# P times V with plain fp32 operands, two heads in two 64-column tiles of the array

## The chip, the cores and the metric

One Trainium2 chip; the program runs on 1 core of it. A core has five engines with queues of their own: TensorE (PE, with its weight loads shown apart as PEld), VectorE (DVE), ScalarE (ACT), GpSimd (POOL) and SyncE (SP, which issues the DMAs here). The metric is the device time of one execution in microseconds (us), the median of several runs.

## The reference, cut to what matters

A conditioning layer, then one transformer layer with a mixture of experts, on x of 4 sequences of 256 tokens and 256 channels, all in fp32. The part that the change touches is attention: 32 query heads of 64 channels share 8 heads of keys and values, four to one.

```
q = (h @ wq).reshape(B, S, NHEADS, HEAD_DIM)      # B, S = 4, 256; 32 heads of 64
k = (h @ wk).reshape(B, S, KVHEADS, HEAD_DIM)     # 8 heads
v = (h @ wv).reshape(B, S, KVHEADS, HEAD_DIM)
q, k = _rope(q, k)
scores = einsum('bqhd,bkhd->bhqk', q, k) / sqrt(HEAD_DIM), causal mask
attn = softmax(scores, -1)
o = einsum('bhqk,bkhd->bqhd', attn, v)            # P times V: the product that is changed
x = x + o @ wo
```

After it come a norm, a router that takes 4 of 16 experts, and the 16 experts, each computed for all tokens.

## The kernel before, in words

Every fp32 product is made of three products of rounded parts: an operand is split into hi (the value rounded to the type fp32r) and lo (the rest), and `three` (L284 to L288) issues hi x hi, hi x lo and lo x hi into one accumulation. The split of a result that lies in PSUM takes two instructions: ACT copies it to the hi tile (the write rounds it), then DVE subtracts hi from the PSUM value into the lo tile.

Attention runs in 32 steps: for each of the 8 groups g of heads, the 4 sequences b. A step handles four query heads as two pairs p = 0, 1. The order on each engine is written out by hand in a function `step` for that engine, with semaphores between the engines; g runs through a hardware loop for all but the first and last group. A step overlaps three stages of three sequences:

- on PE, in this order: scores of pair 0 (L369, and the mask by a bf16 product, L372); the q, k, v projection of the next sequence (`proj`, L286 to L288 on hT); transposes of pair 1's probabilities of the sequence before (`probT`, L384); P times V of pair 0 of the sequence before (`value`, L286 to L288 on pT and v); scores of pair 1; transposes of the next q and k (`qkT`, L348 and L351); the output projection of two sequences back (`output`, on oT); `value` of pair 1; `probT` of pair 0.
- on DVE: the row maxima (nmax, L840), the rope products (`columns`: rc and rs_, L817 and L818), 1/sum (rinv, L847), and the lo halves: v_lo (L824), pT_lo (L851), oT_lo (L858), qT_lo and kT_lo (L831, L833); the residual (y, L865).
- on ACT: the exponentials (prob, L622) and the hi halves: v_hi (L646), pT_hi (L630), oT_hi (L639), qT_hi and kT_hi (L653, L654).
- on POOL, which can't read PSUM: the rope sums (rot, L1051 and L1053), prob times rinv (L1062), and a quarter of the weight split for the next group (L996 to L1016; in the last group the first experts' weights instead).

What PE waits for at the places that matter here: `scores` waits until the exponentials of the pair before have read the two score banks (exp_set); `qkT` waits for the rope sums on POOL (rope_add) and for the split of v (vl_set); `probT` for the normalised probabilities and for the transposed pair before to have left PSUM; `value` for the split of the transposed probabilities, pT; `output` for oT_lo.

`value` takes a pair of heads at once. v is stored twice side by side, so that the stationary tile is 128 keys by 2 x 64 columns, and the moving operand holds the transposed probabilities of both heads: the first 128 keys against all 256 queries of each head (512 columns), the other 128 keys against the last 128 queries (256 columns). Three products each, 6 matmuls per pair. Every product computes both heads' columns on both halves of the partitions; of the result, head h is read at partitions 64h to 64h + 63 and columns 256h to 256h + 255, in one instruction per head (L637 to L640 and L856 to L860).

After the last step the rest of the pipeline drains without a projection to fill it, the norms of the second half begin, and then the experts run in a loop of their own.

Of the kernel before, what the change touches and what calls it, by code (L numbers as in the profile page):

```python
# [25 lines left out]
P = 128  # L26
# [16 lines left out]
def build(nc, small, w3, w2c, b2, xT, xn, rope, mask, attw, expw, out):  # L43
    with ExitStack() as outer:
        def sem(name):
            return outer.enter_context(nc.semaphore(name))
# [37 lines left out]
        kT_lo = keep("kT_lo", [P, S], F32R)  # L84
        v_hi = keep("v_hi", [P, B, 2, 2, HD], F32R)
        v_lo = keep("v_lo", [P, B, 2, 2, HD], F32R)
        prob = keep("prob", [P, 2, 2, 3 * P])
        pT_hi = keep("pT_hi", [P, 2, 2, 3 * P], F32R)
        pT_lo = keep("pT_lo", [P, 2, 2, 3 * P], F32R)
        nmax = keep("nmax", [P, 2, 2, 2])  # L90
# [83 lines left out]
        rope_mul = sem("rope_mul")  # L174
        vh_set = sem("vh_set")
        vl_set = sem("vl_set")
        rope_add = sem("rope_add")
# [8 lines left out]
        pT_ps = sem("pT_ps")  # L186
        pTh_set = sem("pTh_set")
        pTl_set = sem("pTl_set")
        pv_ps = sem("pv_ps")
# [93 lines left out]
        def _(pe):  # L283
# [58 lines left out]
            def qkT(g, b):  # L342
                i = 4 * g + b
                pe.wait_ge(rope_add, i + 1)
                pe.wait_ge(vl_set, i + 1)
                for p in range(2):
                    for t in range(2):
                        pe.transpose(psum[:, QT, p * S + t * P:p * S + (t + 1) * P],  # L348
                                     rot[:, t, p * P:(p + 1) * P], ident)
                for t in range(2):  # L350
                    mm = pe.transpose(psum[:, PJ, t * P:(t + 1) * P], rot[:, t, 2 * P:3 * P], ident)  # L351
                mm.then_inc(qkT_ps, 1)
# [23 lines left out]
            def probT(g, b, p):  # L376
                m = 2 * (4 * g + b) + p
                pe.wait_ge(norm_set, m + 1)
                wait(pe, pTl_set, m)
                if isinstance(g, int) and m == 0:  # L380
                    pe.wait_ge(hl_set, B)
                for h in range(2):
                    for blk in range(3):
                        mm = pe.transpose(psum[:, PT_BANK + h, blk * P:(blk + 1) * P],  # L384
                                          prob[:, p, h, blk * P:(blk + 1) * P], ident)
                mm.then_inc(pT_ps, 1)

            def value(g, b, p):

                m = 2 * (4 * g + b) + p  # L390
                pe.wait_ge(pTl_set, m + 1)
                wait(pe, ol_set, m)
                pv = psum[:, PV, :].rearrange("p (h s) -> p h s", h=2)
                for kt in range(2):
                    pt = slice(2 * kt * P, 2 * kt * P + S - kt * P)
                    mm = three(pv[:, :, kt * P:S],
                               v_hi[:, b, kt, :, :].rearrange("p a e -> p (a e)"),
                               v_lo[:, b, kt, :, :].rearrange("p a e -> p (a e)"),
                               pT_hi[:, p, :, pt], pT_lo[:, p, :, pt], kt == 0, kt == 1)
                mm.then_inc(pv_ps, 1)  # L400
# [137 lines left out]
        def _(act):  # L538
# [86 lines left out]

            def probT_hi(g, b, p):
                m = 2 * (4 * g + b) + p
                act.wait_ge(pT_ps, m + 1)
                wait(act, pv_ps, m - 1)
                act.activation(pT_hi[:, p, :, :], psum[:, PT_BANK:PT_BANK + 2, 0:3 * P], ACT.Copy)\  # L630
                   .then_inc(pTh_set, 1)

            def value_hi(g, b, p):
                i = 4 * g + b
                act.wait_ge(pv_ps, 2 * i + p + 1)
                wait(act, wo_ps, i - 1)
                for h in range(2):  # L637
                    r = slice(h * HD, (h + 1) * HD)
                    ins = act.activation(oT_hi[r, b % 2, p, :], psum[r, PV, h * S:(h + 1) * S], ACT.Copy)  # L639
                ins.then_inc(oh_set, 1)  # L640

            def values_hi(g, b):
                i = 4 * g + b
                act.wait_ge(rope_mul, 2 * i + 2)
                for t in range(2):
                    ins = act.activation(v_hi[:, b, t, :, :],  # L646
                                         psum[:, PJ + t, None, ROT:QKV].to_broadcast([P, 2, HD]), ACT.Copy)
                ins.then_inc(vh_set, 1)

# [9 lines left out]

            values_hi(0, 0)  # L660
            qk_hi(0, 0)
# [3 lines left out]
            def step(g, b, has1, has2, more):  # L665
                prv = before(g, b)
                exps(g, b, 0)
                if more:
                    values_hi(*after(g, b))
                if has1:  # L670
                    probT_hi(*prv, 1)
                    value_hi(*prv, 0)
# [5 lines left out]
                if has1:  # L678
                    value_hi(*prv, 1)
                probT_hi(g, b, 0)  # L680

            run_steps(act, step)
            root(4)
            probT_hi(KV - 1, B - 1, 1)
            value_hi(KV - 1, B - 1, 0)
# [39 lines left out]
        def _(dve):  # L725
# [94 lines left out]

            def values_lo(g, b):
                dve.wait_ge(vh_set, 4 * g + b + 1)
                for t in range(2):
                    ins = dve.tensor_tensor(v_lo[:, b, t, :, :],  # L824
                                            psum[:, PJ + t, None, ROT:QKV].to_broadcast([P, 2, HD]),
                                            v_hi[:, b, t, :, :].bitcast(F32), ALU.subtract)
                ins.then_inc(vl_set, 1)

            def qk_lo(g, b):
# [18 lines left out]

            def probT_lo(g, b, p):
                dve.wait_ge(pTh_set, 2 * (4 * g + b) + p + 1)  # L850
                dve.tensor_tensor(pT_lo[:, p, :, :], psum[:, PT_BANK:PT_BANK + 2, 0:3 * P],  # L851
                                  pT_hi[:, p, :, :].bitcast(F32), ALU.subtract).then_inc(pTl_set, 1)

            def value_lo(g, b, p):
                dve.wait_ge(oh_set, 2 * (4 * g + b) + p + 1)
                for h in range(2):  # L856
                    r = slice(h * HD, (h + 1) * HD)
                    ins = dve.tensor_tensor(oT_lo[r, b % 2, p, :], psum[r, PV, h * S:(h + 1) * S],  # L858
                                            oT_hi[r, b % 2, p, :].bitcast(F32), ALU.subtract)
                ins.then_inc(ol_set, 1)  # L860

# [7 lines left out]
            columns(0, 0, 1)  # L869
            values_lo(0, 0)  # L870
            norm_lo(1)
# [5 lines left out]
            def step(g, b, has1, has2, more):  # L877
# [5 lines left out]
                inverse(g, b, 0)  # L883
                if more:
                    values_lo(*nxt)
                if has1:
                    probT_lo(*prv, 1)
                    value_lo(*prv, 0)
# [6 lines left out]
                if has1:  # L895
                    value_lo(*prv, 1)
                probT_lo(g, b, 0)

            run_steps(dve, step)
            normed(4)  # L900
            probT_lo(KV - 1, B - 1, 1)
            value_lo(KV - 1, B - 1, 0)
# [257 lines left out]
```

## Time and profile before

| what | value |
|---|---|
| time, median of 3 runs | 683.66 us (682.79 to 685.63) |
| span of the profiled execution, first to last instruction | 677.5 us |
| the median less the span: what lies around the span | 6.2 us |
| mean granted clock of TensorE | 0.992 |
| PE busy | 642.9 us, 95% of the span, 4396 matmul records |
| DVE, ACT, POOL busy | 75%, 51%, 50% |
| DMA | 22.42 MB, mean 33 GB/s |

The page of the profile gives the span of the profiled execution and not its whole time, so the difference of the table stands for that. In 40 slices of the span, PE shows 9 tenths or more from about 60 us on, but for one dip near 390 us, where attention ends and the experts begin; there the granted clock falls too. A busy PE is not a PE at its peak: matmuls are pipelined, each record reaches from its dispatch to a modelled end, and records overlap. So the cost of a matmul in a stream is read from the distance of the starts of neighbours, not from its own length.

### The profile page before, as it was taken

The numbers are of one execution on the slowest core, as the hardware profiler recorded it, in microseconds if no ns is written. First come the engines' busy times: TensorE is split into PE (matmuls) and PEld (weight loads), VectorE is DVE, ScalarE is ACT, GpSimd is POOL, SyncE is SP. The second block draws the span as 40 slices with busy tenths as digits, with TensorE's granted clock in tenths as the row PEclk, the third lists the DMA queues.
The fourth block names the chain that finished last, engine by engine and source line by source line (L and its number), as shares of the span: only waits on it lengthen the run. The fifth ranks groups of instructions, "written<-read, shape, count | busy, mean of one in ns | idle before, by whom it ended". The sixth has DMA issues, their size and how long they took to land.

```text
span 677.5 us, 13361 instructions
## 1 busy us (share of the span) xinstructions
PE 642.9 (95%) x4396; PEld 555.1 (82%) x4396; DVE 506.4 (75%) x1058; ACT 348.3 (51%) x1055; POOL 338.4 (50%) x397
## 2 busy tenths in 40 slices
PE   2789999999999999999999689999999999999997
PEld 2667888888888888888888567888888888888887
DVE  7778888888888888888888766766666666666665
ACT  4667666666767666666766755322222222222221
POOL 6256667665666757666677610333333333333330
PEclk9999999999999999999999989999999999999999
DMA  7100100100101001010003010111111111111001
GB/s 263 41 0 1 41 2 1 39 0 1 37 0 39 0 0 39 0 39 0 0 1 109 2 46 1 48 47 46 46 46 46 46 46 46 46 46 46 0 0 62
DMA packets 7546, 22.42 MB, mean 33 GB/s; under 512 B 738, under 2 KB 4324, under 8 KB 7524
## 3 DMA queue, kind: packets, MB, share of 16 engines
q1 hardware_dynamic: 7524, 22.14, 9.7%
q8 instruction: 12, 0.20, 0.1%
q14 instruction: 10, 0.08, 0.0%
HBM read 21.09 MB, written 1.05 MB: 33 GB/s over the span
## 4 chain that ended last, share of the span: by engine, by line
PE 47%; POOL 24%; issue 16%; DVE 7%; ACT 4%; POOLq 1%; DMA 0%; SPq 0%; DVEq 0%; ACTq 0%
PE psum L286 15%; PE psum L288 14%; PE psum L287 14%; POOL prob L1062 9%; POOL rot L1051 8%; POOL rot L1053 2%; ACT prob L622 2%; POOL att_hi L996 2%; POOL att_lo L1006 2%; POOL att_lo L1016 1%; DVE nmax L840 1%; DVE oT_lo L858 1%; DVE xa L750 1%; PE psum L369 1%; DVE pT_lo L851 1%
## 5 line engine op out<-in xcount | busy, mean ns | idle before, releaser
L1062 POOL TENSOR_TENSOR prob<-prob,rinv 128x256 f32<-128x256 f32 (+1 forms) x128 | 103.3, 829 | 87.7 <-DVE rinv L847 87.7
L622 ACT ACTIVATE prob<-psum,nmax 128x128 f32<-128x128 f32 (+1 forms) x256 | 104.3, 420 | 79.2 <-DVE nmax L840 79.2
L996 POOL TENSOR_TENSOR exp_hi<-exp_raw,ones 128x1536 fp32r<-128x1536 f32 x16 | 44.0, 2749 | 155.3 <-PE psum L288 155.3
L949 DVE TENSOR_TENSOR aT_lo<-prod,aT_hi 128x512 fp32r<-128x512 f32 x64 | 70.8, 1106 | 47.5 <-ACT aT_hi L706 47.5
L286 PE MATMUL psum<-actT_hi,exp_hi 128*128 128x512 f32 x256 | 102.1, 399 | 0.6 <-DVE actT_lo L799 0.6
L706 ACT ACTIVATE aT_hi<-prod 128x512 fp32r<-128x512 f32 x64 | 40.5, 632 | 119.3 <-DVE prod L946 119.3
L288 PE MATMUL psum<-actT_hi,exp_lo 128*128 128x512 f32 x256 | 101.3, 396 | 0.0
L287 PE MATMUL psum<-actT_lo,exp_hi 128*128 128x512 f32 x256 | 100.8, 394 | 0.0
L1051 POOL TENSOR_TENSOR rot<-rc,rs_ 128x160 f32<-128x160 f32 x128 | 63.5, 528 | 48.2 <-DVE rs_ L818 48.2
L946 DVE TENSOR_TENSOR prod<-psum,sil 128x512 f32<-128x512 f32 x64 | 44.0, 688 | 51.0 <-ACT sil L703 30.5
L288 PE MATMUL psum<-exp_hi,aT_lo 128*128 128x256 f32 x256 | 71.9, 281 | 0.0
L286 PE MATMUL psum<-exp_hi,aT_hi 128*128 128x256 f32 x256 | 71.9, 281 | 0.0
L287 PE MATMUL psum<-exp_lo,aT_hi 128*128 128x256 f32 x256 | 71.8, 280 | 0.0
L703 ACT ACTIVATE sil<-psum 128x512 f32<-128x512 f32 x64 | 37.9, 592 | 64.3 <-PE psum L288 64.2
L851 DVE TENSOR_TENSOR pT_lo<-psum,pT_hi 128x768 fp32r<-128x768 f32 x64 | 61.3, 958 | 8.4 <-ACT pT_hi L630 7.4
L840 DVE TENSOR_REDUCE nmax<-psum 128x2 f32<-128x256 f32 (+1 forms) x128 | 65.1, 551 | 1.5 <-PE psum L372 0.4
L288 PEld LDWEIGHTS psum<-actT_hi,exp_lo 128*128 128x128 f32 x256 | 48.0, 188 | 12.2
L286 PEld LDWEIGHTS psum<-actT_hi,exp_hi 128*128 128x128 f32 x256 | 48.2, 188 | 10.8 <-issue 0.7
L1094 POOL TENSOR_TENSOR exp_lo<-exp_raw,exp_hi 128x1536 fp32r<-128x1536 f32 x16 | 56.5, 3530 | 1.1
L384 PE MATMUL psum<-sm,prob 128*128 128x128 f32 x384 | 52.5, 272 | 4.5 <-DVE pT_lo L851 3.8
L287 PEld LDWEIGHTS psum<-actT_lo,exp_hi 128*128 128x128 f32 x256 | 48.2, 188 | 10.2
L959 DVE SCALAR_TENSOR_TENSOR y<-psum,gates,y 128x256 f32<-128x256 f32 x128 | 54.4, 477 | 1.3 <-PE psum L288 1.0
(127 smaller groups left out, 1690.2 us busy)
## 6 DMA issues: line engine op xcount, KB each, us to landing
exp_raw<-in_expw SPq DMA_DIRECT2D x16, 768.0 KB, 4.3
att_raw<-in_attw SPq DMA_DIRECT2D x8, 640.0 KB, 3.8
xTs<-in_xT SPq DMA_DIRECT2D x4, 256.0 KB, 4.4
x_sb<-in_xn SPq DMA_DIRECT2D x1, 1024.0 KB, 5.4
res<-y SPq DMA_DIRECT2D x4, 256.0 KB, 2.2
rope_sb<-in_rope SPq DMA_DIRECT2D x1, 640.0 KB, 7.9
w_raw<-in_w2c SPq DMA_DIRECT2D x1, 256.0 KB, 3.3
w_sb<-in_w SPq DMA_DIRECT2D x1, 128.0 KB, 2.2
```

The costliest lines, as they stand in the source:

```text
L286: pe.matmul(out_ap, sh, mh, start=start, stop=False)
L287: pe.matmul(out_ap, sh, ml, start=False, stop=False)
L288: return pe.matmul(out_ap, sl, mh, start=False, stop=stop)
L622: ins = act.activation(prob[:, p, h, c], psum[:, S_BANK + h, c], ACT.Exp, bias=nmax[:, p, t, h:h + 1], accum_out=rsum[:, p, t, h:h + 1])
L840: ins = dve.tensor_reduce(nmax[:, p, t, :], psum[:, S_BANK:S_BANK + 2, t * P:t * P + (t + 1) * P], X, ALU.max, negate=True)
L851: dve.tensor_tensor(pT_lo[:, p, :, :], psum[:, PT_BANK:PT_BANK + 2, 0:3 * P], pT_hi[:, p, :, :].bitcast(F32), ALU.subtract).then_inc(pTl_s ...
L949: dve.tensor_tensor(aT_lo[:, hf, q, :], prod[:, q, :], aT_hi[:, hf, q, :].bitcast(F32), ALU.subtract).then_inc(al_set, 1)
L959: ins = dve.scalar_tensor_tensor(out=y[:, tile, :], in0=psum[:, 4 + 2 * hf + c, tt * D:(tt + 1) * D], scalar=gates[:, tile, bass.ds(e, 1)] ...
L996: return pool.tensor_tensor(dst, src, ones[:, 0:1].to_broadcast(shape), ALU.mult)
L1051: pool.tensor_tensor(r[:, t, 0:GH + 1, a, :], c[:, t, :, a, :], s[:, t, :, 1 - a, :], ALU.add)
L1062: ins = pool.tensor_tensor(pr, pr, rinv[:, p, t, :, None].to_broadcast([P, 2, w]), ALU.mult)
L1094: pool.tensor_tensor(exp_lo[:, par, :], exp_raw[:, par, :], exp_hi[:, par, :].bitcast(F32), ALU.subtract).then_inc(expw_split, 1)
```

## The change

The products of `value` take plain fp32 operands in one call each, in place of the three calls on hi and lo. v is kept once, unsplit (v_sb, 64 columns), and the transposed probabilities are kept once, unsplit (pT). Each head of a pair has its own matmul with a 64-column stationary tile; head 0 writes partitions 0 to 63 of the PSUM bank, head 1 partitions 64 to 127, both at columns 0 to 255. ACT's two copies for v shrink to 64 columns and DVE's v_lo goes. ACT's copy pT_hi goes, and DVE's subtraction pT_lo becomes a copy out of PSUM (`probT_out`), which no longer waits for ACT. Since the result of a pair now lies in one block, oT_hi and oT_lo take one instruction of 128 partitions each, in place of two of 64.

```diff
         def value(g, b, p):
             m = 2 * (4 * g + b) + p
-            pe.wait_ge(pTl_set, m + 1)
+            pe.wait_ge(pT_set, m + 1)
             wait(pe, ol_set, m)
-            pv = psum[:, PV, :].rearrange("p (h s) -> p h s", h=2)
             for kt in range(2):
                 pt = slice(2 * kt * P, 2 * kt * P + S - kt * P)
-                mm = three(pv[:, :, kt * P:S],
-                           v_hi[:, b, kt, :, :].rearrange("p a e -> p (a e)"),
-                           v_lo[:, b, kt, :, :].rearrange("p a e -> p (a e)"),
-                           pT_hi[:, p, :, pt], pT_lo[:, p, :, pt], kt == 0, kt == 1)
+                for h in range(2):
+                    mm = pe.matmul(psum[h * HD:(h + 1) * HD, PV, kt * P:S], v_sb[:, b, kt, :],
+                                   pT[:, p, h, pt], start=kt == 0, stop=kt == 1)
             mm.then_inc(pv_ps, 1)
...
-        def probT_hi(g, b, p):
-            m = 2 * (4 * g + b) + p
-            act.wait_ge(pT_ps, m + 1)
-            wait(act, pv_ps, m - 1)
-            act.activation(pT_hi[:, p, :, :], psum[:, PT_BANK:PT_BANK + 2, 0:3 * P], ACT.Copy)\
-               .then_inc(pTh_set, 1)
...
         def value_hi(g, b, p):
...
-            for h in range(2):
-                r = slice(h * HD, (h + 1) * HD)
-                ins = act.activation(oT_hi[r, b % 2, p, :], psum[r, PV, h * S:(h + 1) * S], ACT.Copy)
-            ins.then_inc(oh_set, 1)
+            act.activation(oT_hi[:, b % 2, p, :], psum[:, PV, 0:S], ACT.Copy).then_inc(oh_set, 1)
...
-                ins = act.activation(v_hi[:, b, t, :, :],
-                                     psum[:, PJ + t, None, ROT:QKV].to_broadcast([P, 2, HD]), ACT.Copy)
-            ins.then_inc(vh_set, 1)
+                ins = act.activation(v_sb[:, b, t, :], psum[:, PJ + t, ROT:QKV], ACT.Copy)
+            ins.then_inc(v_set, 1)
...
-        def probT_lo(g, b, p):
-            dve.wait_ge(pTh_set, 2 * (4 * g + b) + p + 1)
-            dve.tensor_tensor(pT_lo[:, p, :, :], psum[:, PT_BANK:PT_BANK + 2, 0:3 * P],
-                              pT_hi[:, p, :, :].bitcast(F32), ALU.subtract).then_inc(pTl_set, 1)
+        def probT_out(g, b, p):
+            m = 2 * (4 * g + b) + p
+            dve.wait_ge(pT_ps, m + 1)
+            wait(dve, pv_ps, m - 1)
+            dve.tensor_copy(pT[:, p, :, :], psum[:, PT_BANK:PT_BANK + 2, 0:3 * P]).then_inc(pT_set, 1)
...
         def value_lo(g, b, p):
...
-            for h in range(2):
-                r = slice(h * HD, (h + 1) * HD)
-                ins = dve.tensor_tensor(oT_lo[r, b % 2, p, :], psum[r, PV, h * S:(h + 1) * S],
-                                        oT_hi[r, b % 2, p, :].bitcast(F32), ALU.subtract)
-            ins.then_inc(ol_set, 1)
+            dve.tensor_tensor(oT_lo[:, b % 2, p, :], psum[:, PV, 0:S], oT_hi[:, b % 2, p, :].bitcast(F32),
+                              ALU.subtract).then_inc(ol_set, 1)
```

On PE, in each step, between the transposes of pair 1's probabilities (`probT`) and the scores of pair 1, `value` of pair 0 stood so before (the last row is the first row of the scores):

```order
L384 MATMUL psum<-sm,prob 128x128 x6
L286 MATMUL psum<-pT_hi,v_hi 128x512
L287 MATMUL psum<-pT_lo,v_hi 128x512
L288 MATMUL psum<-pT_hi,v_lo 128x512
L286 MATMUL psum<-pT_hi,v_hi 128x256
L287 MATMUL psum<-pT_lo,v_hi 128x256
L288 MATMUL psum<-pT_hi,v_lo 128x256
L369 MATMUL psum<-kT_hi,qT_hi 128x128 x2
```

And now (the names are the same, with pT and v_sb for the unsplit operands; the shape is that of the output):

```order
L380 MATMUL psum<-sm,prob 128x128 x6
L392 MATMUL psum<-pT,v_sb 64x256 x2
L392 MATMUL psum<-pT,v_sb 64x128 x2
L365 MATMUL psum<-kT_hi,qT_hi 128x128 x2
L365 MATMUL psum<-kT_lo,qT_hi 128x128 x2
```

Six calls on 128 partitions of output have become four on 64, in the order head 0, head 1 of the first keys, head 0, head 1 of the second; nothing else of PE's order moves.

On DVE, from the reciprocal behind the rope products in a step to the maxima at the start of the next step, before:

```order
L847 RECIPROCAL rinv<-rsum 128x4
L824 TENSOR_TENSOR v_lo<-psum,v_hi 128x128 x2
L851 TENSOR_TENSOR pT_lo<-psum,pT_hi 128x768
L858 TENSOR_TENSOR oT_lo<-psum,oT_hi 64x256 x2
L840 TENSOR_REDUCE nmax<-psum 128x2 x2
L831 TENSOR_TENSOR qT_lo<-psum,qT_hi 128x512
L833 TENSOR_TENSOR kT_lo<-psum,kT_hi 128x256
L847 RECIPROCAL rinv<-rsum 128x4
L865 TENSOR_TENSOR y<-psum,y 128x512
L858 TENSOR_TENSOR oT_lo<-psum,oT_hi 64x256 x2
L851 TENSOR_TENSOR pT_lo<-psum,pT_hi 128x768
L840 TENSOR_REDUCE nmax<-psum 128x2 x2
```

And now:

```order
L819 RECIPROCAL rinv<-rsum 128x4
L825 COPY pT<-psum 128x768
L829 TENSOR_TENSOR oT_lo<-psum,oT_hi 128x256
L812 TENSOR_REDUCE nmax<-psum 128x2 x2
L803 TENSOR_TENSOR qT_lo<-psum,qT_hi 128x512
L805 TENSOR_TENSOR kT_lo<-psum,kT_hi 128x256
L819 RECIPROCAL rinv<-rsum 128x4
L835 TENSOR_TENSOR y<-psum,y 128x512
L829 TENSOR_TENSOR oT_lo<-psum,oT_hi 128x256
L825 COPY pT<-psum 128x768
L812 TENSOR_REDUCE nmax<-psum 128x2 x2
```

The two v_lo instructions are gone, each pair of oT_lo instructions is one, and the copy of pT stands where pT_lo stood. ACT's order loses pT_hi twice a step and one of each pair of oT_hi; the rest keeps its place.

## Rows read from the trace of the kernel before

**Rows 1.** Busy by stretch: us; PE, PEld, DVE, ACT, POOL (records); PEclk, DMA, GB/s.
```profile
160.00:240.00 80.00, 79.68 (x634) 68.93 (x633) 69.22 (x155) 54.12 (x188) 52.68 (x82) 1.00 0.05 16
...
450.00:670.00 220.00, 220.00 (x1254) 191.31 (x1253) 136.55 (x211) 61.85 (x105) 75.12 (x24) 1.00 0.11 39
```

**Rows 2.** PE in order of time, one step: start us, us, line, operation.
```profile
301.08 0.28 PE L287 MATMUL psum<-pT_lo,v_hi 128*128 128x256 f32 x1
301.20 0.28 PE L288 MATMUL psum<-pT_hi,v_lo 128*128 128x256 f32 x1
301.41 0.33 PE L369 MATMUL psum<-kT_hi,qT_hi 64*128 64x128 f32 x2
301.57 0.28 PE L369 MATMUL psum<-kT_lo,qT_hi 64*128 64x128 f32 x2
...
302.33 0.28 PE L369 MATMUL psum<-kT_lo,qT_hi 64*128 64x256 f32 x2
302.44 0.28 PE L369 MATMUL psum<-kT_hi,qT_lo 64*128 64x256 f32 x2
302.65 0.29 PE L372 MATMUL psum<-mask_sb,ident_bf 128*128 128x128 bf16 x2
302.95 0.66 PE L348 MATMUL psum<-sm,rot 128*128 128x128 f32 x4
...
304.96 0.28 PE L288 MATMUL psum<-att_hi,oT_lo 128*128 x1
...
306.13 0.82 PE L384 MATMUL psum<-sm,prob 128*128 128x128 f32 x6
306.97 0.33 PE L369 MATMUL psum<-kT_hi,qT_hi 64*128 64x128 f32 x2
...
308.22 0.29 PE L372 MATMUL psum<-mask_sb,ident_bf 128*128 128x128 bf16 x2
308.32 0.42 PE L286 MATMUL psum<-att_hi,hT_hi 128*128 x1
...
310.51 0.82 PE L384 MATMUL psum<-sm,prob 128*128 128x128 f32 x6
...
312.32 0.33 PE L369 MATMUL psum<-kT_hi,qT_hi 64*128 64x128 f32 x2
```

**Rows 3.** Groups of PE instructions, whole program: busy us, mean ns of one.
```profile
L384 PE MATMUL psum<-sm,prob 128*128 128x128 f32 x384 | 52.5, 272 | 4.5 <-DVE pT_lo L851 3.8 <-POOL prob L1062 0.7
...
L294 PE MATMUL psum<-sm,w_sb 128*128 128x4 f32 x4 | 1.0, 353 | 3.5 <-DMA w_sb<-in_w 3.5
```

**Rows 4.** DVE in order of time, same step; brackets: idle before and releaser.
```profile
301.68 0.49 DVE L824 TENSOR_TENSOR v_lo<-psum,v_hi 128x128 fp32r<-128x128 f32 x2 [0.15 <-ACT v_hi L646]
...
304.14 1.02 DVE L840 TENSOR_REDUCE nmax<-psum 128x2 f32<-128x256 f32 x2
...
307.62 0.85 DVE L858 TENSOR_TENSOR oT_lo<-psum,oT_hi 64x256 fp32r<-64x256 f32 x2
308.50 0.96 DVE L851 TENSOR_TENSOR pT_lo<-psum,pT_hi 128x768 fp32r<-128x768 f32 x1
309.37 1.01 DVE L840 TENSOR_REDUCE nmax<-psum 128x2 f32<-128x256 f32 x2
```

**Rows 5.** ACT in order of time, same step.
```profile
305.20 0.37 ACT L622 ACTIVATE prob<-psum,nmax 128x128 f32<-128x128 f32 x1 [0.46 <-DVE nmax L840]
...
307.59 0.81 ACT L630 ACTIVATE pT_hi<-psum 128x768 fp32r<-128x768 f32 x1
```

**Rows 6.** POOL in order of time, next step.
```profile
311.26 1.51 POOL L1051 TENSOR_TENSOR rot<-rc,rs_ 128x160 f32<-128x160 f32 x3 [1.01 <-DVE rs_ L818]
```

**Rows 7.** All engines in order of time, end of attention.
```profile
385.88 0.84 PE L384 MATMUL psum<-sm,prob 128*128 128x128 f32 x6 [3.08 <-DVE pT_lo L851]
...
396.37 0.39 PE L286 MATMUL psum<-att_hi,oT_hi 128*128 128x256 f32 x1 [1.31 <-DVE oT_lo L858]
```

**Rows 8.** PEld, the weight loads, same step.
```profile
301.09 0.19 PEld L288 LDWEIGHTS psum<-pT_hi,v_lo 128*128 128x128 f32 x1
```

More of the change, by code:

```diff
@@ L84, in build @@
         kT_lo = keep("kT_lo", [P, S], F32R)
-        v_hi = keep("v_hi", [P, B, 2, 2, HD], F32R)
-        v_lo = keep("v_lo", [P, B, 2, 2, HD], F32R)
+        v_sb = keep("v_sb", [P, B, 2, HD])
         prob = keep("prob", [P, 2, 2, 3 * P])
-        pT_hi = keep("pT_hi", [P, 2, 2, 3 * P], F32R)
-        pT_lo = keep("pT_lo", [P, 2, 2, 3 * P], F32R)
+        pT = keep("pT", [P, 2, 2, 3 * P])
         nmax = keep("nmax", [P, 2, 2, 2])
@@ L174, in build @@
         rope_mul = sem("rope_mul")
-        vh_set = sem("vh_set")
-        vl_set = sem("vl_set")
+        v_set = sem("v_set")
         rope_add = sem("rope_add")
@@ L186, in build @@
         pT_ps = sem("pT_ps")
-        pTh_set = sem("pTh_set")
-        pTl_set = sem("pTl_set")
+        pT_set = sem("pT_set")
         pv_ps = sem("pv_ps")
@@ L344, in qkT @@
                 pe.wait_ge(rope_add, i + 1)
-                pe.wait_ge(vl_set, i + 1)
+                pe.wait_ge(v_set, i + 1)
                 for p in range(2):
@@ L378, in probT @@
                 pe.wait_ge(norm_set, m + 1)
-                wait(pe, pTl_set, m)
+                wait(pe, pT_set, m)
                 if isinstance(g, int) and m == 0:
@@ L636, in value_hi, with values @@
                 wait(act, wo_ps, i - 1)
-                for h in range(2):
-                    r = slice(h * HD, (h + 1) * HD)
-                    ins = act.activation(oT_hi[r, b % 2, p, :], psum[r, PV, h * S:(h + 1) * S], ACT.Copy)
-                ins.then_inc(oh_set, 1)
-            def values_hi(g, b):
+                act.activation(oT_hi[:, b % 2, p, :], psum[:, PV, 0:S], ACT.Copy).then_inc(oh_set, 1)
+            def values(g, b):
                 i = 4 * g + b
@@ L658, in residual_squares @@
                 squares(n)
-            values_hi(0, 0)
+            values(0, 0)
             qk_hi(0, 0)
@@ L668, in step @@
                 if more:
-                    values_hi(*after(g, b))
+                    values(*after(g, b))
                 if has1:
-                    probT_hi(*prv, 1)
                     value_hi(*prv, 0)
@@ L679, in step @@
                     value_hi(*prv, 1)
-                probT_hi(g, b, 0)
             run_steps(act, step)
             root(4)
-            probT_hi(KV - 1, B - 1, 1)
             value_hi(KV - 1, B - 1, 0)
@@ L819, in columns @@
                    .then_inc(rope_mul, 1)
[L821 to L827, printed above, removed]
             def qk_lo(g, b):
@@ L869, in _ @@
             columns(0, 0, 1)
-            values_lo(0, 0)
             norm_lo(1)
@@ L883, in step @@
                 inverse(g, b, 0)
-                if more:
-                    values_lo(*nxt)
                 if has1:
-                    probT_lo(*prv, 1)
+                    probT_out(*prv, 1)
                     value_lo(*prv, 0)
@@ L896, in step @@
                     value_lo(*prv, 1)
-                probT_lo(g, b, 0)
+                probT_out(g, b, 0)
             run_steps(dve, step)
             normed(4)
-            probT_lo(KV - 1, B - 1, 1)
+            probT_out(KV - 1, B - 1, 1)
             value_lo(KV - 1, B - 1, 0)
```

## The prediction

> **What bounds the kernel now.** I read the busy time by stretch first: in the middle of attention PE is busy for 79.68 of 80 us, DVE for 69.22, POOL for 52.68 and ACT for 54.12, and behind attention PE is busy all the time [rows 1]. The experts have no line of the change in them, so what it does is done in attention: 32 steps (L384's 384 transposes are 12 a step [rows 3]), with their start and end.
>
> Next, PE in order of time. A step lasts 10.91 us (scores of pair 1 at 301.41 and again at 312.32). What PE still waits for is read where the same change of work stands once with a wait and once without. The qkT transposes start 0.30 us after the pair of mask products at 302.65; the projection starts 0.10 after such a pair at 308.22: 0.20 us of wait. The scores at 306.97 start 0.295 us after the sixth transpose (306.13 + 5 x 0.109, below), but 0.21 us after the last P times V product at 301.20: some 0.09 us of wait [rows 2]. So 0.29 us of a step is waiting; the other 10.62 us is PE's own stream, and any change in P times V counts in full.
>
> Three prices are read there too. A product of 256 columns in fp32r costs 0.12 us in a stream (301.08 to 301.20). Two score products of 256 columns each, on the two halves of the rows, start together and the next two follow 0.11 us later (302.33, 302.44): tiles of the array do run side by side. And where PE goes from one tiling of the array to another it loses about 0.10 us: 0.21 from 301.20 to 301.41 and from 302.44 to 302.65, less the 0.11 that the last product streams; the first load of weights behind it then costs 0.05 that is otherwise hidden (0.16 from 301.41 to 301.57 in place of 0.11) [rows 2].
>
> **P times V on PE.** The new products are plain fp32, which the trace nearly lacks. L294 issues two such calls and leaves four records [rows 3], so a call is two records, and a pair of heads has 8: four of 256 columns and four of 128. For the stream of a record there are two neighbours: fp32r, 0.12 us for 256 columns; and the fp32 transposes, six in 0.82 us [rows 2] at 0.272 each [rows 3], that is (0.82 - 0.272)/5 = 0.109 us for 128 columns, about twice as much a column. I take the second, being fp32 itself: 0.218 us for 256 columns, 0.109 for 128.
>
> The records of one head follow each other in one tile, and matmuls start in program order. Then head 1's first record can start with head 0's second, and no earlier: 3 x 0.218 = 0.654 for the first keys; of the second, head 0's first record lies beside head 1's last, head 0's second ends at 0.763 and head 1 ends at 0.872. So 0.87 us if the two tiles run side by side, 4 x 0.218 + 4 x 0.109 = 1.31 if they take turns, and, with fp32r's rate and side by side, 0.44.
>
> Pair 0 stands between the transposes at 310.51 (the sixth starts at 311.06) and the scores at 312.32: 1.26 us. Now: 0.11 for that transpose, 0.10 for the change of tiling, 0.05 for the first load, 0.87, and 0.10 for the change to the scores: 1.23, or 0.03 less. Pair 1 stands between output's last product at 304.96 and the transposes at 306.13: 1.17 us with no change of tiling. Now 0.12 + 0.10 + 0.05 + 0.87 + 0.10 and 0.05 for the transposes' own first load: 1.29, or 0.12 more [rows 2]. Together PE's stream grows by 0.09 us a step: less arithmetic, but two more changes of tiling at pair 1 and one more at pair 0.
>
> The Trainium skill speaks for two tiles beside each other: the page "TensorE: Matmul & The Clock Gate", section "Measured speedup vs the span model", gives 2.38 times for three column tiles; no row here has a column tile, and by that figure the sum would be the one with 0.87.
>
> **What goes on DVE and ACT.** v_lo goes (0.49 us), one oT_lo of two goes twice a step (half of 0.85 each), and the copy of pT takes the place of pT_lo: 0.96 us now [rows 4], and ACT's copy of the same tile takes 0.81 [rows 5]; I take 0.88; from end to end that leaves DVE with 1.3 to 1.6 us less a step, out of 9.4 (69.22 / 80 x 10.91) [rows 1]. On ACT pT_hi goes twice (0.81 each) and half of the oT_hi copies.
>
> This shortens both waits. For qkT: rot on POOL starts when DVE's rs_ is there, after an idle 1.01 us [rows 6], and rs_ follows nmax on DVE. Ahead of nmax at 309.37 stand oT_lo (0.85) and pT_lo, which can start only when pT_hi has ended at 308.40 [rows 4, 5]. With one oT_lo and no ACT in between, nmax can start 0.43 us earlier and a little more; its scores were in PSUM at 308.51 (308.22 + 0.29) [rows 2]. So rot comes 0.45 us earlier, more than the 0.20 that PE waits, and this cover holds until pair 0 on PE shrinks by over 0.25. For the scores: the exponentials of pair 1 start at 305.20 behind 0.46 us in which ACT waits for nmax [rows 5]; nmax at 304.14 [rows 4] can move up by v_lo's 0.49 alone, to no earlier than 302.94 when its scores are ready (302.65 + 0.29 [rows 2]). So the exponentials come up to 0.46 us earlier, and the 0.09 us goes. POOL, with 52.68 of 80 us [rows 1], has room. What is late next is PE itself.
>
> A step then takes 10.91 - 0.29 + 0.09 = 10.71 us. I count 30 of the 32, the first and the last apart: -0.20 x 30 = -6.0 us.
>
> **The two ends.** At the end PE stands for 3.08 us at 385.88 and 1.31 us at 396.37 behind DVE's pT_lo and oT_lo [rows 7]. In the first chain, two of the halved oT_lo and the copy without ACT before it give at most 0.43 + 0.43 + 0.45 = 1.3 us; I keep 0.85, since norms of the second half stand on DVE behind it. Before the second wait ACT and DVE take two instructions of half the partitions each, and will take one: about 0.8 us. That is -1.65 us; the bounds are 0 and -2.1. The first steps, whose exponentials also wait on DVE, give back one v_lo, 0.5 us (0 to 1.5).
>
> Sum: -6.0 - 1.65 - 0.5 = -8.2 us on the span of 677.5, so 669.3; with the 6.2 us around the span, 675.5 us against the median of 683.66. Its own range is 668 to 684: 0.87 and the changes of tiling may be off by 0.12 us a pair, 0.24 a step, 7 us.
>
> **Rivals.**
> - The tiles take turns. Place: the 8 records of a pair in `value`. Price: 1.31 - 0.87 = 0.44 us a pair, 0.87 a step, and the step becomes 10.71 + 0.87 = 11.58; +0.67 x 30 - 2.2 = +18, or 701.6 us. It is slower as soon as a pair costs over 0.14 us more than I say. For it: both heads' moving operands come from the same 128 partitions, where the scores' tiles read different ones, and no column tile is in the trace. Against it: the scores' pairs show that the array can run two tiles at once [rows 2].
> - Weights are not loaded ahead. If a column tile's load can't lie beside the running matmul, 7 of the 8 loads cost 0.05 us each, 0.35 a pair, 0.7 a step: 675.5 + 21 = 696.5 us. Against it: the load for L288 at 301.09 runs beside L287's matmul at 301.08, on the same rows of the array [rows 2, 8]. The Trainium skill has this as a rule ("TensorE: Matmul & The Clock Gate", section "The mechanism" under row and column tiling): a load overlaps a matmul in flight only if its row group differs, which the two tiles' groups don't. By that rule the time is this rival's; the trace disagrees for the whole array and has no column tile.
> - Plain fp32 streams at fp32r's rate: 0.44 in place of 0.87 a pair, so 0.86 a step; pair 0 then shrinks by 0.46, which is 0.21 over the cover of qkT, and that much comes back as a wait for rot. -0.65 x 30 = -19.5 more: 656 us. Against it: the transposes at twice that rate.
> - DVE and ACT give nothing, and the waits stay, because something else of the step (POOL's normalise, the projection) releases them at the same time: +0.09 x 30 - 2.2 = 684 us, no change. Against it: the brackets that name DVE's nmax and rs_ [rows 5, 6].
>
> **How the numbers follow.** My case 0.50, tiles in turn 0.18, loads not ahead 0.08, fp32r's rate 0.12, no relief 0.12. Half a per cent, about what can be told from no change, is 3.4 us: faster means under 680.2, slower over 687.1. My case lies under 680.2 in four of five, within in the rest; fp32r's rate is faster; no relief is mostly within, a little to both sides; the first two rivals are slower. Faster 0.54, same 0.18, slower 0.28. The range, 656 to 702, reaches the fast and the slow rival's values; about half of each and a rest beyond are left out, less than 0.2.
>
> **What would show it.** Right: eight records a pair in `value`, head 1's first record starting with head 0's second, some 0.87 us from the first to the end of the last; a step of 10.7 us; qkT 0.10 us behind the mask products; rot starting 0.4 us earlier against the projection. Wrong: a `value` of over 1.2 us, with records of the two heads in a row (turns) or a load between all of them (loads); 0.11 us between records of 256 columns (fp32r's rate); or waits for rot and the exponentials of the old length.

## The result and the profile after

The changed kernel takes 664.53 us (median of 4 runs, 662.29 to 665.69) against 684.64 (4 runs, 682.79 to 686.04): a ratio of 0.9707, interval 0.9676 to 0.9738. The forecast had 675.5. The direction came as forecast, with the waits and the prices behind it; the gain is 20 us and not 8, because the two heads of a pair start together and not one behind the other.

A page line first, the chain of work that ended last, its shares by engine, before and now: PE held 47% of it and now holds 88%.

```profile
PE 47%; POOL 24%; issue 16%; DVE 7%; ACT 4%; POOLq 1%; DMA 0%; SPq 0%; DVEq 0%; ACTq 0%
...
PE 88%; DVE 4%; ACT 3%; POOL 3%; issue 2%; DMA 1%; SPq 0%; DVEq 0%; ACTq 0%; POOLq 0%
```

Then the busy time in the stretch of [rows 1], with the columns of that group.

```profile
160.00:240.00 80.00, 80.00 (x709) 66.22 (x706) 63.56 (x133) 39.89 (x168) 56.07 (x87) 1.00 0.05 16
```

DVE and ACT have less to do than in [rows 1], though more steps fall into the 80 us: per step DVE has 63.56 / 80 x 10.25 = 8.1 us where it had 9.4. A step, from the scores of one pair to the same scores again, is 10.25 us on the mean (10.24 or 10.26), where it was 10.91. This is PE in order of time over one step, to be laid beside [rows 2] (start us, us, line, operation):

```profile
298.87 0.33 PE L365 MATMUL psum<-kT_hi,qT_hi 64*128 64x128 f32 x2
...
300.12 0.28 PE L368 MATMUL psum<-mask_sb,ident_bf 128*128 128x128 bf16 x2
300.22 0.42 PE L282 MATMUL psum<-att_hi,hT_hi 128*128 x1
...
302.42 0.82 PE L380 MATMUL psum<-sm,prob 128*128 128x128 f32 x6
303.16 0.87 PE L392 MATMUL psum<-pT,v_sb 128*64 128x256 f32 x8
303.96 0.33 PE L365 MATMUL psum<-kT_hi,qT_hi 64*128 64x128 f32 x2
...
305.21 0.29 PE L368 MATMUL psum<-mask_sb,ident_bf 128*128 128x128 bf16 x2
305.34 0.61 PE L344 MATMUL psum<-sm,rot 128*128 128x128 f32 x4
...
307.30 0.28 PE L284 MATMUL psum<-att_hi,oT_lo 128*128 x1
307.51 0.87 PE L392 MATMUL psum<-pT,v_sb 128*64 128x256 f32 x8
308.31 0.88 PE L380 MATMUL psum<-sm,prob 128*128 128x128 f32 x6
309.11 0.33 PE L365 MATMUL psum<-kT_hi,qT_hi 64*128 64x128 f32 x2
```

The reader is to see three things. The qkT transposes follow the mask products after 0.13 us (305.21 to 305.34), before after 0.30. The scores follow the sixth transpose (308.31 + 0.06 for its first load + 5 x 0.109 = 308.91) after 0.20, before after 0.295. And a `value`, from its first record to the next work, is 0.80 us in both places (303.16 to 303.96, 307.51 to 308.31), though the length that the row prints is 0.87: that one includes the modelled tail of the last record.

Inside a `value`, the same view cut off at 303.3, 303.5 and 303.7 counts the records that have started:

```profile
303.16 0.44 PE L392 MATMUL psum<-pT,v_sb 128*64 128x256 f32 x2
...
303.16 0.65 PE L392 MATMUL psum<-pT,v_sb 128*64 128x256 f32 x4
...
303.16 0.76 PE L392 MATMUL psum<-pT,v_sb 128*64 128x256 f32 x6
```

They start in twos. The starts in the trace are 303.163 and 303.170, 303.431 and .437, 303.647 and .652, 303.756 and .762: a distance of 0.268 with the first load in it, 0.216 for 256 columns, 0.109 for 128. The first pair cannot be two records of one head, since those stand 0.216 apart, and with one head alone the records start one at a time (below): both heads start 7 ns apart. (The trace gives a record's shape and not its head.)

DVE in the same step, to be laid beside [rows 4]:

```profile
299.13 0.41 DVE L829 TENSOR_TENSOR oT_lo<-psum,oT_hi 128x256 fp32r<-128x256 f32 x1
299.46 0.95 DVE L825 COPY pT<-psum 128x768 f32<-128x768 f32 x1
300.44 1.02 DVE L812 TENSOR_REDUCE nmax<-psum 128x2 f32<-128x256 f32 x2
...
305.54 1.02 DVE L812 TENSOR_REDUCE nmax<-psum 128x2 f32<-128x256 f32 x2 [0.53 <-PE psum L368]
```

The maxima of pair 0 start 1.57 us after their scores (300.44 - 298.87), where it was 2.40 (309.37 - 306.97 in [rows 4] and [rows 2]). The maxima of pair 1 now wait for PE itself. The copy of pT takes 0.95, not 0.88. The rope sums follow on POOL:

```profile
302.52 2.07 POOL L1018 TENSOR_TENSOR rot<-rc,rs_ 128x160 f32<-128x160 f32 x4 [0.77 <-DVE rs_ L798]
```

They start 2.30 us behind the projection (302.52 - 300.22), where it was 2.94 (311.26 in [rows 6], 308.32 in [rows 2]): 0.64 earlier, and 0.45 was forecast.

The two waits at the end of attention, which answer to [rows 7]:

```profile
372.63 0.85 PE L380 MATMUL psum<-sm,prob 128*128 128x128 f32 x6 [1.84 <-DVE pT L825]
...
382.75 0.39 PE L282 MATMUL psum<-att_hi,oT_hi 128*128 128x256 f32 x1 [0.44 <-DVE oT_lo L829]
```

3.08 and 1.31 us became 1.84 and 0.44: 2.1 us less.

### The profile page after: what moved, and what is told of

Same layout as the page of the kernel before. It is cut to its first block, busy times and chain, and to the rows that moved or that the text cites. A ratio compares the mean times of both kernels' runs of the same rounds, so it can differ in the third digit from the quotient of the medians.

```text
span 663.9 us, 13361 instructions
## 1 busy us (share of the span) xinstructions
PE 631.6 (95%) x4524; PEld 531.8 (80%) x4524; DVE 464.7 (70%) x930; ACT 276.4 (42%) x927; POOL 339.1 (51%) x397
## 4 chain that ended last, share of the span: by engine, by line
PE 88%; DVE 4%; ACT 3%; POOL 3%; issue 2%; DMA 1%; SPq 0%; DVEq 0%; ACTq 0%; POOLq 0%
PE psum L282 20%; PE psum L284 19%; PE psum L283 19%; PE psum L365 9%; PE psum L392 7%; PE psum L380 6%; PE psum L368 4%; PE psum L344 2%; ACT prob L616 2%; PE psum L347 1%; POOL rot L1018 1%; DVE xa L730 1%; DVE var L758 1%; DMA xTs<-in_xT 1%; POOL prob L1029 0%
## 5 line engine op out<-in xcount | busy, mean ns | idle before, releaser
L916 DVE TENSOR_TENSOR aT_lo<-prod,aT_hi 128x512 fp32r<-128x512 f32 x64 | 69.3, 1082 | 48.8 <-ACT aT_hi L686 48.8
L686 ACT ACTIVATE aT_hi<-prod 128x512 fp32r<-128x512 f32 x64 | 40.5, 632 | 119.2 <-DVE prod L913 119.2
L825 DVE COPY pT<-psum 128x768 f32<-128x768 f32 x64 | 60.2, 940 | 0.0
L380 PE MATMUL psum<-sm,prob 128*128 128x128 f32 x384 | 54.9, 279 | 2.1 <-DVE pT L825 2.0
L392 PE MATMUL psum<-pT,v_sb 128*64 128x256 f32 (+1 forms) x512 | 55.8, 339 | 0.0
```

The costliest lines, as they stand in the source:

```text
L392: mm = pe.matmul(psum[h * HD:(h + 1) * HD, PV, kt * P:S], v_sb[:, b, kt, :], pT[:, p, h, pt], start=kt == 0, stop=kt == 1)
L825: dve.tensor_copy(pT[:, p, :, :], psum[:, PT_BANK:PT_BANK + 2, 0:3 * P]).then_inc(pT_set, 1)
L916: dve.tensor_tensor(aT_lo[:, hf, q, :], prod[:, q, :], aT_hi[:, hf, q, :].bitcast(F32), ALU.subtract).then_inc(al_set, 1)
```

## Experiments

The theory after the result: the waits went as forecast (some 0.3 us of a step); plain fp32 has the rate that was taken from the transposes; and the two heads' tiles run beside each other from the first record on, each at its own pace, so that a pair costs 0.65 us of stream and not 0.87. Rivals: plain fp32 is cheaper than thought and the tiles take part of their time in turns; DVE's and ACT's relief is worth more; the start of the kernel changed.

**The changed kernel again** (nothing edited).

> The changed kernel once more, on the chip of this call, for a second profile of its start: two executions of the same program may differ by the granted clock of the first 60 us. Theory (the steady steps are the same and only start and end differ): steps of 10.25 us in any execution, spans that differ by up to 6 us with the clock at the start. Rival (the change itself makes the start slow): the start of the third step at 50 us or later again, as in the first profile, where the kernel before had it at 45.7.

660.08 us (658.22 to 660.87) beside 684.55 of before on the same chip: ratio 0.9639, 0.9609 to 0.9668. The step is again 10.25 us. The start isn't the same. Busy time in the first 60 us, columns as in [rows 1], of the changed kernel's first profile:

```profile
0.00:60.00 60.00, 41.28 (x212) 34.05 (x213) 37.00 (x91) 28.73 (x95) 24.79 (x41) 0.77 0.24 86
```

of the same program here:

```profile
0.00:60.00 60.00, 38.52 (x252) 31.46 (x253) 41.49 (x100) 31.47 (x107) 28.46 (x44) 1.00 0.25 86
```

and of the kernel before:

```profile
0.00:60.00 60.00, 39.77 (x255) 33.35 (x256) 44.07 (x109) 35.28 (x114) 29.05 (x44) 0.97 0.25 86
```

One program had a granted clock of 0.77 on the mean in one execution and 1.00 in another, and 212 against 252 matmul records done in the same 60 us; the spans are 663.9 and 657.6. In the first profile whole stretches ran at the lower level, 1.2 GHz, such as this one:

```profile
20.00:24.00 4.00, 4.00 (x16) 3.13 (x15) 2.49 (x13) 2.81 (x11) 0.00 (x0) 0.50 0.27 110
```

In the 20 us ahead of it PE was busy for 6.63 us, and for 6.43 in the execution that kept the full clock, so this does not tell the two apart; what drew the lower clock was not tried. The step that began at 45.7 us in the kernel before began at 50.4 in the first profile and begins at 47.3 here. So the difference between the two profiles of the changed kernel is not the change. The 1.6 us that remain are there at the first scores already (35.8 us before, 37.5 here); in the runs with the same code up to that place the first scores start between 36.2 and 40.5, so no gain or loss of the start is shown.

**The relief of DVE and ACT alone.** The kernel before, with PE's six products a pair kept; the lo parts of P and of v are left out (hi stands in their place), so that DVE and ACT do just what they do in the changed kernel, but for the doubled copy of v.

```diff
-                               pT_hi[:, p, :, pt], pT_lo[:, p, :, pt], kt == 0, kt == 1)
+                    vk = v_hi[:, b, kt, :, :].rearrange("p a e -> p (a e)")
+                    mm = three(pv[:, :, kt * P:S], vk, vk, pT_hi[:, p, :, pt], pT_hi[:, p, :, pt], kt == 0, kt == 1)
...
+                dve.tensor_copy(pT_hi[:, p, :, :], psum[:, PT_BANK:PT_BANK + 2, 0:3 * P]).then_inc(pTl_set, 1)
```

> The kernel before with PE's stream left as it is (six fp32r products a pair, 128 columns of weights, the hi parts taken in place of the lo parts of P and v), but with the load of DVE and ACT that the changed kernel has: no lo half of v, one DVE copy in place of pT_hi and pT_lo, one instruction each for oT_hi and oT_lo. It leaves out the lo parts of P and v. Theory (relief takes PE's 0.29 us of waits a step, as predicted, and PE's own stream gave the rest): a step of 10.62 us against 10.91, about 8.7 us in 30 steps and 2 at the ends, some 674 us. Rival (the waits were not DVE's and ACT's): a step of 10.9, 683 us. Second rival (relief gives more than the waits and is most of the whole gain): a step near 10.25, 665 us.

671.86 us (670.2 to 672.41), ratio 0.9848 (0.978 to 0.9916). PE in order of time over a step:

```profile
247.22 0.33 PE L369 MATMUL psum<-kT_hi,qT_hi 64*128 64x128 f32 x2
...
248.46 0.28 PE L372 MATMUL psum<-mask_sb,ident_bf 128*128 128x128 bf16 x2
248.58 0.61 PE L348 MATMUL psum<-sm,rot 128*128 128x128 f32 x4
...
251.71 0.82 PE L384 MATMUL psum<-sm,prob 128*128 128x128 f32 x6
252.46 0.33 PE L369 MATMUL psum<-kT_hi,qT_hi 64*128 64x128 f32 x2
...
257.80 0.33 PE L369 MATMUL psum<-kT_hi,qT_hi 64*128 64x128 f32 x2
```

The step is 10.59 on the mean (247.22 to 257.80 here), 0.32 less than before, with 0.12 from the masks to qkT and 0.20 from the sixth transpose (251.71 + 0.545) to the scores. So the relief is 0.32 us a step; 0.29 was forecast.

**Plain fp32 on the whole array.** The changed kernel with v doubled to 128 columns and one call a key block for both heads; what it evacuates is cut in two again.

```diff
-                    for h in range(2):
-                        mm = pe.matmul(psum[h * HD:(h + 1) * HD, PV, kt * P:S], v_sb[:, b, kt, :],
-                                       pT[:, p, h, pt], start=kt == 0, stop=kt == 1)
+                    mm = pe.matmul(pv[:, :, kt * P:S], v_sb[:, b, kt, :, :].rearrange("p a e -> p (a e)"),
+                                   pT[:, p, :, pt], start=kt == 0, stop=kt == 1)
```

> Plain fp32 operands as in the changed kernel, but on the whole array: v twice side by side, one call for both heads of a pair, no column tiles. Theory (a plain fp32 record streams 128 columns in 0.109 us, and the gain on PE comes from the two tiles beside each other): the pair's stream is 4 x 0.218 + 4 x 0.109 = 1.31 us against 1.06 in the kernel before, no change of tiling, the waits gone: a step of 10.62 + 0.50 = 11.12 us, some 691 us, slower than before. Rival (plain fp32 itself is cheap, 0.65 us a pair on any tiling): a step of about 9.9 us, some 653 us.

683.71 us (682.1 to 687.56), ratio 1.0013 (0.9979 to 1.0048). PE in order of time:

```profile
242.69 0.82 PE L380 MATMUL psum<-sm,prob 128*128 128x128 f32 x6
243.34 1.46 PE L392 MATMUL psum<-pT,v_sb 128*128 128x512 f32 x4
244.73 0.33 PE L365 MATMUL psum<-kT_hi,qT_hi 64*128 64x128 f32 x2
...
255.81 0.33 PE L365 MATMUL psum<-kT_hi,qT_hi 64*128 64x128 f32 x2
```

A `value` is 1.39 us with the change to the scores' tiling (243.34 to 244.73), 1.31 of it stream: the rate taken from the transposes is right. The step of 11.08 is 0.49 longer than with six fp32r products. The 4 records here have 512 and 256 columns, two each, where the tiles have 256 and 128. Without the tiles the change loses 0.49 a step and wins 0.32 by the relief, and the time is that of before within the noise. The 691 us named above was too high although the step it named, 11.12, came out within 0.04: it is what 0.21 more in each of 30 steps makes, without the ends, and from the last step's first scores to the end of the span this run takes 302.3 us, where it was 304.3. With that and 0.17 a step, +3 us was due; the medians show -0.3, with an interval up to +3.3, and what is left cannot be told from the differences between executions.

**The heads one after the other.** The two loops of `value` exchanged, so that all of head 0 stands ahead of head 1 in PE's program.

```diff
-                for kt in range(2):
-                    pt = slice(2 * kt * P, 2 * kt * P + S - kt * P)
-                    for h in range(2):
+                for h in range(2):
+                    for kt in range(2):
+                        pt = slice(2 * kt * P, 2 * kt * P + S - kt * P)
```

> The changed kernel with the two loops of P times V exchanged: all records of head 0 (256, 256, 128, 128 columns), then all of head 1. Theory (each tile of the array takes its own next record, PE starts matmuls of different tiles out of program order): records of the two heads still start in twos, 256, 256, 128, 128; a pair 0.80 us from its first record to the next work, a step of 10.25, 664.5 us as in the changed kernel. Rival (matmuls start in program order, and the two heads lie side by side in the changed kernel for another reason): only one record of each overlaps, 0.654 + 0.654 - 0.109 = 1.20 us of stream, 0.55 more a pair, a step of 11.35, some 697 us.

662.23 us (659.64 to 663.97), ratio 0.9723 (0.9652 to 0.9794), step 10.25. This is what PE did in the first half microsecond of a `value`, by groups of one shape (busy us, mean ns):

```profile
L392 PE MATMUL psum<-pT,v_sb 128*64 128x256 f32 x4 | 0.7, 404 | 0.0
```

and its place in order of time:

```profile
240.30 0.88 PE L392 MATMUL psum<-pT,v_sb 128*64 128x256 f32 x8
241.11 0.88 PE L380 MATMUL psum<-sm,prob 128*128 128x128 f32 x6
```

Up to 240.75 four records of 256 columns have started, and none of 128; in the program head 0's two records of 128 stand ahead of head 1's first of 256. No two records of one head start closer than 0.109 us, so the twos are one of each head, and head 1 overtook head 0's. The starts are 240.299 and .312, 240.566 and .579, 240.781 and .795, 240.891 and .904, and the whole is 0.81 us, as with the loops the other way round. In all 50 `value`s from 80 to 340 us the first two records start 13 or 14 ns apart here and 6 or 7 in the changed kernel's first profile, so the engine did get them in another order. Matmuls of two column tiles did not start in the order of the program.

**One head alone** (`for h in range(1)`; the other head's product is left out).

> The changed kernel with the products of head 1 of each pair left out (its output is not the product). Theory (the second tile is free): a pair still takes 0.80 us, a step 10.25, 664.5 us. Rival (the tiles share something, such as the reading of the moving operand, and the second head costs a part): a pair shorter by 0.1 us or more, a step of 10.05 or less, 658 us or less.

661.89 us (660.91 to 663.18), ratio 0.9711 (0.9643 to 0.9778).

```profile
248.51 0.43 PE L392 MATMUL psum<-pT,v_sb 128*64 128x256 f32 x1
...
248.51 0.86 PE L392 MATMUL psum<-pT,v_sb 128*64 128x256 f32 x4
249.31 0.33 PE L365 MATMUL psum<-kT_hi,qT_hi 64*128 64x128 f32 x2
...
259.54 0.33 PE L365 MATMUL psum<-kT_hi,qT_hi 64*128 64x128 f32 x2
```

The first row is the view cut off at 248.7: one record has started, where with both heads there are two. `value` is 0.80 us, as with both heads, and the step 10.23 against 10.25: the second tile costs next to nothing here. The rival that has the tiles partly in turns falls with it.

**Both pairs' `value` in one place.** `value` of pair 1 moved up behind that of pair 0, between the projection and the scores of pair 1 (with the transposes of pair 1 between the two halves of the projection), to save the changes of tiling around it.

```diff
                 if more:
                     proj(*nxt, 0)
-                    proj(*nxt, 1)
                 if has1:
                     probT(*prv, 1)
+                if more:
+                    proj(*nxt, 1)
+                if has1:
                     value(*prv, 0)
+                    value(*prv, 1)
                 scores(g, b, 1)
...
-                if has1:
-                    value(*prv, 1)
                 probT(g, b, 0)
```

> The changed kernel with P times V of both pairs in one place, between the second half of the projection and the scores of pair 1 (pair 1's result in the free half of the PSUM bank; the transposes of pair 1 move between the halves of the projection; DVE and ACT follow). Theory (a change of tiling costs PE 0.10 us and the first load behind it 0.05): two changes and two exposed loads less a step, 0.30 us: a step of 9.95, some 655.5 us. Rival (PE then waits for the rope sums, for the transposed probabilities or for the evacuation, whose cover was that place): a step of 10.2 or more, 662 us or more.

672.28 us (669.99 to 673.21), ratio 0.9812 (0.9781 to 0.9844): 12 us slower than the changed kernel beside it.

```profile
240.40 0.82 PE L380 MATMUL psum<-sm,prob 128*128 128x128 f32 x6
241.71 0.33 PE L365 MATMUL psum<-kT_hi,qT_hi 64*128 64x128 f32 x2 [0.50 <-ACT prob L618]
...
246.00 1.52 PE L393 MATMUL psum<-pT,v_sb 128*64 128x256 f32 x16
...
250.90 0.82 PE L380 MATMUL psum<-sm,prob 128*128 128x128 f32 x6
```

The step is 10.50. PE's own stream fell to 9.93, as the changes of tiling were priced, but the scores of pair 0 now stand 0.77 us behind the last transpose instead of 0.20 (241.71 less 240.40 + 0.545), waiting for the exponentials of pair 1. These start as far behind their scores as before the edit (2.99 us, 250.44 less 247.45; 3.00 in the changed kernel, 306.96 less 303.96), so they are not late: the `value` that was taken away had covered them. The rival came true, and the 655.5 us missed.

**The mask products together.** In the scores, the mask products of both query blocks stand behind all score products, which saves two changes of tiling a pair.

```diff
-                                      start=n == 0, stop=False)
+                                      start=t == 0 and n == 0, stop=False)
+                for t in range(2):
                     for h in range(2):
...
-                                       mask_sb[:, :], start=False, stop=True)
+                                       mask_sb[:, :], start=False, stop=t == 1)
```

> The changed kernel with the scores' mask products of both query blocks behind all the score products of a pair, so that a pair goes from half-row tiles to the whole array once and not twice. Theory (a change of tiling costs 0.10 us, the exposed load 0.05): two changes and one load less a pair, 0.25 us, 0.50 a step: 9.75 us, or 9.85 with some 0.1 us of new wait for the rope sums, which had 0.17 us of margin; 649 to 652 us. Rival (DVE, ACT and POOL bind at once): a step of 10.1 or more, 660 us or more.

651.13 us (645.38 to 651.82), ratio 0.9485 (0.9434 to 0.9536): it beats both kernels.

```profile
243.08 0.33 PE L365 MATMUL psum<-kT_hi,qT_hi 64*128 64x128 f32 x2
...
243.97 0.40 PE L369 MATMUL psum<-mask_sb,ident_bf 128*128 128x128 bf16 x4
244.32 0.66 PE L344 MATMUL psum<-sm,rot 128*128 128x128 f32 x4
...
248.15 0.33 PE L365 MATMUL psum<-kT_hi,qT_hi 64*128 64x128 f32 x2
...
249.03 0.40 PE L369 MATMUL psum<-mask_sb,ident_bf 128*128 128x128 bf16 x4
249.24 0.42 PE L282 MATMUL psum<-att_hi,hT_hi 128*128 x1
...
252.98 0.33 PE L365 MATMUL psum<-kT_hi,qT_hi 64*128 64x128 f32 x2
```

The step is 9.91, 0.34 less than the changed kernel's (9.75 to 9.85 was expected, and 649 to 652 us). Scores of pair 0 with their masks take 1.09 (248.15 to 249.24) where they took 1.35 (298.87 to 300.22), so a pair gives 0.26; at pair 1 about 0.14 of that comes back as a wait: qkT starts 0.35 after its four mask products (243.97 to 244.32), the projection 0.21 after the same four.

**Both edits.**

> Both edits together: P times V of both pairs in one place, and the masks behind the score products. Theory (the prices add up while PE is the bound): 10.25 - 0.30 - 0.50 = 9.45 us a step and 641 us, less what new waits take; I expect about 9.65 and 647 us. Rival (the other engines' chain binds from about 9.8 us a step): not better than the masks alone, 650 us or more.

657.78 us (655.12 to 658.53), ratio 0.9594 (0.9563 to 0.9625).

```profile
242.86 0.33 PE L365 MATMUL psum<-kT_hi,qT_hi 64*128 64x128 f32 x2 [0.50 <-ACT prob L619]
```

The step is 10.17: the loss of the moved `value` stays (the scores wait 0.50 us for the exponentials), and the masks alone are better. The 647 us missed, and the rival's "not better than the masks alone" came true.

## Why the prediction was wrong in size

Its mechanism held, but for one step; some sizes were off beside it.

- **The step that failed** is "matmuls start in program order. Then head 1's first record can start with head 0's second, and no earlier", and with it the 0.87 us of a pair. The heads start 7 ns apart, and 13 ns apart where three more records of head 0 stand between them in the program; a pair is 2 x 0.218 + 2 x 0.109 = 0.65 us of stream. That is 0.22 a pair, 0.44 a step, 13 us over the 30 steps, and the miss of the step is 10.71 - 10.25 = 0.46; with 0.65 in place of 0.87 the forecast's own sum gives some 662 us. The trace of before could not show this. Its score products start two at a time [rows 2], but the program issues them by turns, one record for each row half, so they start in program order as well. That tiles run side by side was read from them rightly; the order was taken as given.
- **The range.** 664.53 lies in the wide range of 656 to 702, but below the 668 to 684 that the case's own sum was given. The wide range reaches so low for fp32r's rate, a rival that fell; that it holds the result is luck.
- The parts, each by its own run: relief -0.32 (forecast -0.29); plain fp32 on the whole array +0.49 (by the forecast's rate 1.31 a pair in place of six fp32r products, 3 x 0.24 + 3 x 0.12 = 1.08 by the price in [rows 2], which makes +0.46); two tiles -0.83, which is 2 x 0.66 of stream less 0.49 given back, where three more changes of tiling and three first loads make 0.45 by their prices. The sum is -0.66, from 10.91 to 10.25.
- Changes of tiling at 0.10 and the exposed load at 0.05: right. From the last product to the first record of a `value`, and from its last record to the next work, it is again 0.10 more than the product streams (302.96 to 303.16, 307.30 to 307.51). On the whole array, where the tiling stays, `value` follows the transposes without it (243.34 is six times 0.109 behind 242.69). Pair 0 became 1.00 us (from 1.26), pair 1 1.07 with the transposes' own first load (from 1.17); 1.23 and 1.29 were forecast, each 0.22 or 0.23 too much.
- Both waits went, and the cover for qkT was larger than the 0.25 of the prediction, as the rope sums came 0.64 earlier and not 0.45: pair 0 shrank by 0.26 with no new wait, and of the 0.26 that the masks' experiment takes from pair 1, 0.12 was still covered and 0.14 came back.
- The copy of pT was 0.94 us on the mean, not 0.88; PE didn't see it.
- **The ends.** The waits behind attention gave 2.1 us, at the far bound of what was named, for 1.65. The first steps, for which 0.5 was named, gave nothing that can be told from the differences between executions.
- **What lies around the span** is 1.8 us (665.69 less a span of 663.9; 659.41 less 657.6), not 6.2. This term drops out of the forecast, which is the median of before less 8.2. The profile of before was of a short execution: its span of 677.5 stands beside spans of 681.7 to 685.9 in seven later runs, and 675.2 in the fastest of thirteen others. By spans, the changed kernel's second profile stands 19.9 us below that of before: steady steps -18.9, the end -2.6, the start +1.6.
- Rivals: tiles in turn falls (0.80 us a `value`, one head as long as two). So does "weights not loaded ahead", and with it, for this case and in the form cited there, the rule of the Trainium skill, "TensorE: Matmul & The Clock Gate", section "The mechanism", that a load overlaps a matmul in flight only if its row group differs: seven further loads at 0.05 us would make a `value` 1.15 us, and it is 0.80. The same section of the Trainium skill says that matmuls start and end strictly in program order; the run with the heads one after the other shows otherwise for the starts in two column tiles (240.312 for head 1's first, 240.566 for head 0's second). fp32r's rate falls by the run on the whole array. No relief falls by the second experiment.

## What to carry to other kernels

Where two matmul streams go to different tiles of the array, try the price of two queues that run beside each other, not of one list: here the cost was one tile's own stream, and the second tile was all but free. Before you assume an order, ask whether the trace could show another: products that the program issues by turns start in twos either way, and a run with one tile's work all ahead of the other's tells the two apart. Each change of tiling costs about 0.10 us on PE, so group the work by tiling; but before a piece is moved off its place, see which chain it covers: the mask products covered little and gave 9 us, `value` covered the exponentials and its move cost 12.

## What the runs showed of the hardware

- Plain fp32 calls leave two records each, and one record of 256 columns takes 0.216 us, of 128 columns 0.109, in a stream; fp32r takes 0.12 us for 256 [rows 2]. One plain call in place of three fp32r products is a loss on the whole array (11.08 against 10.59 us a step) and here a gain only with two tiles (10.25).
- Two column tiles of the array, fed from the same 128 partitions, ran side by side at full pace (0.80 us a `value` with one head or two) and started their matmuls out of the program's order (240.312 ahead of 240.566). Loads of weights lay beside matmuls in flight (a load at 303.217, matmuls from 303.163 and 303.170): only the first load shows, as 0.05 us (0.268 less 0.216).
- A change between tilings of the array, or back to the whole of it, cost PE about 0.10 us, and 0.05 for the first load behind it; two changes and one load less gave 0.26 (1.35 to 1.09).
- The granted clock of the first 60 us was 0.77 on the mean in one execution and 1.00 in another of one program, with spans 6 us apart. The steady step was the same in both, to 0.01 us.
